# Loads into slots that row sums leave: issued by ScalarE on its own queue instead of by SyncE

**Trace summary.** One profiled execution on the slowest core, in us unless ns is written; L12 is line 12 of the kernel. 1 busy time (PEld: TensorE's weight loads), 2 busy tenths in 40 slices (PEclk: granted clock), 3 DMA queues, 4 the chain that ended last, 5 costly groups with the idle time before them and its releaser, 6 DMA issues.

```text
span 964.7 us, 15721 instructions
## 1 busy us (share of the span) xinstructions
PE 880.6 (91%) x6308; PEld 818.6 (85%) x6308; DVE 535.1 (55%) x559; ACT 556.5 (58%) x982; POOL 118.1 (12%) x173
## 2 busy tenths in 40 slices
PE   0277899899899999999999999999999999999997
PEld 0166899799899999999999998989988888888885
DVE  5262251051141434165333146999988888888885
ACT  2834423325424254628866557854488787787785
POOL 4010200010000101012222103312100000000000
PEclk9999999999999999999999999999999999999999
DMA  9999999999999999999999999899999999999910
GB/s 342 418 421 420 422 418 403 414 416 405 423 416 417 415 415 419 421 420 419 419 422 417 416 420 416 348 414 363 339 423 418 397 387 390 391 385 388 388 69 33
DMA packets 53799, 373.39 MB, mean 387 GB/s; under 512 B 6096, under 2 KB 6224, under 8 KB 9312
## 3 DMA queue, kind: packets, MB, share of 16 engines
q1 hardware_dynamic: 52416, 368.14, 93.8%
q0 software_dynamic: 1312, 4.26, 1.3%
HBM read 368.18 MB, written 4.19 MB: 386 GB/s over the span
## 4 chain that ended last, share of the span: by engine, by line
PE 68%; DMA 27%; ACT 3%; SPq 1%; issue 1%; DVE 0%; POOL 0%; ACTq 0%
PE main_ps L900 33%; DMA block_sb<-adj 14%; PE main_ps L929 11%; PE main_ps L937 11%; PE main_ps L931 10%; DMA guest_sb<-rows_adj 7%; DMA block_sb<-rows_adj 4%; DMA guest_sb<-adj 2%; ACT block_sb L1008 1%; ACT guest_sb L1008 1%; PE turn_ps L946 1%; PE z_ps L878 1%; PE main_ps L910 1%; SPq L732 1%; SPq L729 1%
## 5 line engine op out<-in xcount | busy, mean ns | idle before, releaser
L900 PE MATMUL main_ps<-z_sb,block_sb 128*128 128x129 f32 (+1 forms) x3712 | 432.7, 277 | 21.0 <-DMA block_sb<-adj 20.0
L900 PEld LDWEIGHTS main_ps<-z_sb,block_sb 128*128 128x128 f32 x3712 | 424.8, 193 | 25.5 <-DMA block_sb<-adj 25.1
L1008 ACT ACTIVATE block_sb<-block_sb 128x2048 f32<-128x2048 f32 (+3 forms) x101 | 146.2, 1449 | 186.3 <-DMA block_sb<-rows_adj 186.3
L806 DVE TENSOR_TENSOR low_sb<-block_sb,high_sb 128x1024 fp32r<-128x1024 f32 x174 | 206.0, 1228 | 24.8 <-ACT high_sb L1040 24.3
L778 DVE TENSOR_TENSOR total_sb<-total_sb,main_ps 128x516 f32<-128x516 f32 (+1 forms) x98 | 67.5, 689 | 242.2 <-PE main_ps L900 242.1
L1040 ACT ACTIVATE high_sb<-block_sb 128x1024 fp32r<-128x1024 f32 x174 | 173.9, 1050 | 47.2 <-issue 37.6
L929 PE MATMUL main_ps<-high_sb,zhi_sb 128*128 128x512 f32 x456 | 180.1, 395 | 0.0
L931 PE MATMUL main_ps<-high_sb,zlo_sb 128*128 128x512 f32 x456 | 178.0, 390 | 0.0
L937 PE MATMUL main_ps<-low_sb,zhi_sb 128*128 128x512 f32 x456 | 122.5, 390 | 0.0
L900 PE MATMUL main_ps<-z_sb,guest_sb 128*128 128x129 f32 (+1 forms) x832 | 100.7, 281 | 17.4 <-issue 11.0
L900 PEld LDWEIGHTS main_ps<-z_sb,guest_sb 128*128 128x128 f32 x832 | 98.1, 197 | 18.2 <-issue 11.3
(11 more groups left out here) (55 smaller groups left out, 452.6 us busy)
## 6 DMA issues: line engine op xcount, KB each, us to landing
block_sb<-adj SPq DMA_DIRECT2D x203, 1024.0 KB, 9.1
block_sb<-rows_adj SPq DMA_DIRECT2D x74, 1024.0 KB, 10.4
guest_sb<-adj SPq DMA_DIRECT2D x53, 1024.0 KB, 7.9
guest_sb<-rows_adj SPq DMA_DIRECT2D x17, 1024.0 KB, 9.2
x_sb<-x SPq DMA_DIRECT2D x16, 256.0 KB, 9.6
out<-y_sb POOLq DMA_DIRECT2D x16, 256.0 KB, 4.4
wT_sb<-wT SPq DMA_DIRECT2D x1, 64.0 KB, 2.4
bias_sb<-b POOLq DMA_DIRECT2D x1, 64.0 KB, 7.0
```

The source lines that it names most:

```text
L806: nc.vector.tensor_tensor(low_sb[slot_of[n]][:, 2 * h:2 * h + 2], slot_ap(slot_of[n])[:, 2 * h:2 * h + 2], high_sb[(2 * k + h) % HALVES][: ...
L900: mm = nc.tensor.matmul(stat_tile(pair, c, width), tile[:, a, c * P:(c + 1) * P], z_sb[:, j, a, 0:width], start=first and a == 0 and c % 2 ...
L1008: nc.scalar.activation(piece, piece, ACT.Copy, accum_out=pieces_sb[:, s % 2, a, which:which + 1]).then_inc(pieces_done, 1)
```

**Starting point.**

| what | before |
|---|---|
| median of 3 runs | 965.67 us |
| profiled execution: its time, its span | 966.45 us, 964.7 us |
| busy: PE, DVE, ACT, POOL | 880.6, 535.1, 556.5, 118.1 us |
| PE busy in tenths, 40 slices | 0277899899899999999999999999999999999997 |
| DMA busy in tenths, 40 slices | 9999999999999999999999999899999999999910 |
| moved by DMA | 373.39 MB, mean 387 GB/s |
| chain that ended last | PE 68%, DMA 27%, ACT 3% |
| PE waiting for loads, 24 to 640 us | 20.0 us (block_sb) + 6.4 us (guest_sb) |

**Reference program.**

```python
h = jnp.maximum(_layernorm(x, axis=-1), 0.0)          # x: 8192 x 128
A_hat = adj + jnp.eye(8192)
d_inv_sqrt = A_hat.sum(axis=1) ** (-0.5)
A_norm = d_inv_sqrt[:, None] * A_hat * d_inv_sqrt[None, :]
out = x + (A_norm @ h) @ W.T + b
```

**Modification.** Each load whose slot was last held by a "rows" load (89 of them) is now issued by ScalarE, right behind the row sum that leaves the slot, into ScalarE's own DMA queue. SyncE skips those loads and issues the others in the old order. The slots, the bytes and the order of the other work are as they were.

```diff
+        row_number = {n: k for k, n in enumerate(n for n, load in enumerate(loads) if load[0] == "rows")}
+
+        def source(n):
+            return rows_adj[row_number[n]] if n in row_number else adj[loads[n][1], loads[n][2]]
...
                 slot = slot_of[n]
+                if held_before[n] in nat_place:
+                    continue
                 if held_before[n] is not None:
                     wait_left(sp, held_before[n])
...
-                if what == "rows":
-                    sp.dma_start(slot_ap(slot), rows_adj[at]).then_inc(block_loaded[slot], 16)
-                    at += 1
-                else:
-                    sp.dma_start(slot_ap(slot), adj[i, j]).then_inc(block_loaded[slot], 16)
+                sp.dma_start(slot_ap(slot), source(n)).then_inc(block_loaded[slot], 16)
...
                     nc.scalar.activation(piece, piece, ACT.Copy,
                                          accum_out=pieces_sb[:, s % 2, a, which:which + 1]).then_inc(pieces_done, 1)

+                for m in [m for m, before in enumerate(held_before) if before == n]:
+                    act.wait_ge(pieces_done, nat_place[n])
+                    act.dma_start(slot_ap(slot_of[m]), source(m)).then_inc(block_loaded[slot_of[m]], 16)
```

More of the change, by code:

```diff
@@ L708, in _ @@
         def _(sp):
-            at = 0
             for n, (what, i, j, again) in enumerate(plan.sequence):
```

**Effect.** Change in run time: +4.9%.

The changed kernel takes 1012.89 us (median of 4 runs, 1009.62 to 1015.79), the kernel before 965.36 us beside it: a ratio of 1.0487, 95% interval 1.0461 to 1.0513. It is 47.5 us slower. The profiled execution took 1015.79 us, with a span of 1014.0 us against 964.7 us.

The account below looks back on a forecast made before the run. DMA engines and TensorE together were taken as the limit from about 30 to 640 us. 2.6 us of issuing, partly regained, with worse order taking about as much again, gave 965.7 + 2.5 = 968.2 us; range 958 to 978 us.

Parts of the forecast that it names:

- The end moves by what TensorE's idle time before 640 us changes: From about 30 to 640 us TensorE has almost no spare idle time, so changes in its idle time move the end.
- A queue that waits while the transfers are saturated loses no bytes: Removing SyncE's 63.6 and 62.9 us waits on row sums in block slots gains no bytes; only a new order is left.
- The worse order takes about as much again: Up to 640 us, some blocks land up to 2.5 us later, costing about what TensorE regains of 2.6 us issuing.
- Six issues of 0.43 us on ScalarE, 2.6 us, put off the first z: In strip 0, about six ScalarE issues between row sums delay the first z and TensorE's first products by 2.6 us.
- The way to the other side: SyncE refills TensorE's slots earlier, halving 26 us of load waits: about 955 us; chance of over 0.2% faster 0.36.

**Why the prediction was wrong.**

The prediction said 968.2 us and slower; it came out slower, at 1012.89 us, far outside the range of 958 to 978 us. The reasons it gave for slower, issuing on ScalarE and a worse order with two queues that share the DMA engines, are of the right kind, but the second was sized far too small.

**The main cause.** Loads no longer reach SBUF in the order in which the plan needs them. ScalarE issues a load the moment its row sum has left the slot; 39 of its 89 loads went out ahead of loads that the plan has before them, by up to 19 places. They take transfer time from loads that TensorE or the current strip's row sums wait for. That order, put on one queue with SyncE issuing all, took 1008.62 us where the kernel before took 965.30: 43.3 us without a second queue and without an issue on ScalarE, the waiting in line that goes with such an order on one queue included. The second queue is harmful by itself too. With only 53 of the 89 loads moved, those that SyncE had issued within 1 us of the row sum that freed the slot, and SyncE made to wait so that the order was nearly kept, the kernel took 991.26 us; with all loads on SyncE's queue again in that order, save that 24 pairs issued within 0.01 us of each other stood as in the plan, it took 969.50 us. The two losses don't add up, since 43.3 and some 22 us are more than the 47.5 us of the change. How the 47.5 us split between them is therefore not settled; the changed kernel's order on one queue was only some 4 us faster than the changed kernel, but that order had itself come about with two queues.

**"The end moves by what TensorE's idle time before 640 us changes."** Right for the larger part. Up to the same point of its work TensorE was idle 114.65 us instead of 78.0, and its work took 13.35 us longer at a mean granted clock of 0.96 instead of 0.99. The clock wasn't in the prediction: from 200 to 300 us, where TensorE was busy 82.40 us of 100 instead of 95.92, the granted clock was 0.90 instead of 0.98.

**"A queue that waits while the transfers are saturated loses no bytes", so what is left is a small change of order.** The kernel before bears out the first half: its SyncE waited 173.9 us for row sums (47.4 us of them in guest slots, which lie over tiles not yet in use and which the prediction didn't count), and the DMA share was 1.01 from 200 to 300 us. The step from it failed. SyncE's waiting in line was no loss; it was what kept the order. Without it the transfers didn't stay saturated: TensorE stood still for late blocks, so the slots that it holds were left later, and the DMA share from 200 to 300 us fell from 1.01 to 0.92. SyncE's waiting moved rather than went: 407.5 us for products of TensorE, where it had been 238.6 us for these and the 173.9 us for row sums. A share of 1.01 in the old profile said that the transfers had no room left, not that the order was free.

**"The worse order takes about as much again."** This is the term that was mis-sized. The prediction set it at about what TensorE would regain of the 2.6 us of issuing, so at 2.6 us at most; put on one queue, the order measured 43.3 us. The prediction had a late block come up to one load's time (2.5 us) later, with nothing behind it. But the loads through a guest slot form a chain of load, row sum, next load, and a strip's scale, the factor from its row sums without which its z, the operand of the strip's products, can't be formed, waits for every row sum of the strip, so a late load can put off those that follow. The scales were 8.8, 18.5, 31.3 and 44.3 us late at the first, second, fourth and seventh strip. It wasn't mostly the first delay carried on: with all 89 loads moved and SyncE held in the old order through the first strip alone, the first scale was 4.7 us late, the fourth 27.1 and the seventh 33.3, and the kernel took 1008.66 us.

**Six issues of 0.43 us on ScalarE, 2.6 us, put off the first z.** Near, for this part of the delay. Eight issues came before the first strip's last row sum, not six; one took 0.33 us, and the next sum started some 0.4 us after the end of the one before. Small DMAs issued behind 53 sums, all loads left on SyncE, put off the first scale by 3.6 us. TensorE regained most of that, and the run took 1.3 us more (967.46 us; ratio 1.0013, 0.9999 to 1.0027). In the changed kernel the first scale was 8.8 us late; what the issues don't account for goes with the first strip's row loads, the last of which landed at 54.8 us instead of 48.4.

**The way to the other side**, that SyncE freed of its waits refills TensorE's slots earlier, didn't come: TensorE's waits for loads into guest slots rose from 6.4 to 30.7 us, those into block slots from 20.0 to 21.4. Making SyncE wait again for the row sums that it used to wait for, with all 89 loads still ScalarE's, took 1008.18 us (ratio 1.0438, 1.0382 to 1.0495, against 1.0487 for the change), so SyncE's own running ahead gained nothing and lost little.

The Trainium skill, page "DMA: Bandwidth & Descriptors", section "Issuing engines are not separate DMA queues", says that DMAs started by different engines run on the same 16 DMA engines and interleave, and that several issuers save only issuing time; "Queues, rings and completion order" says that each DMA engine takes turns between the queues it has work for, a packet at a time. The trace agrees: with 53 loads moved, two loads issued by SyncE and ScalarE within 0.01 us landed 0.2 us apart and 10.2 us later, where the same two on one queue, in the kernel before, had landed 2.5 us apart, the first after 7.9 us.

**What to carry to other kernels.**

Where a profile shows saturated transfers and a line of loads that wait in order, the order is a resource: ask of each load that a change sends early which load it pushes back, and what chain hangs on that one. The second queue added no bandwidth here (382 GB/s on average up to 690 us, against 412 up to 640 us with one); it made two loads land together at the later time, which hurts when the first of them is the one that is waited for. To price a reordering, put the new order on the old queue: here that one run, at 1008.62 us, showed most of the loss with no second queue and no issuing by ScalarE in it, though with the waiting in line that one queue brings.

**What the runs showed that was not expected.**

- A delay at the start and a disorder differ much in price. With small DMAs issued by ScalarE the first scale was 3.6 us late, the order was kept and the kernel lost 1.3 us; with all 89 loads moved and SyncE held in the old order through the first strip alone, the first scale was 4.7 us late and the kernel lost 43 us.
- Landings on one queue in the old order are evenly spaced (212 of 237 gaps of 2.2 to 2.8 us, none under 1 us). With two queues 39 of 220 gaps were under 1 us and 50 over 4 us, at the same 1 MB a load.
- TensorE's longer waiting was not the whole price: 36.7 us more of it came with 13.35 us of longer work at a lower granted clock (0.96 instead of 0.99).
